# Layer tail of a two-attention block: projections, normalisations and cross attention issued one tile of tokens at a time

### Which function is being tuned?

```python
sa = merge_heads(attention(split_heads(q), split_heads(k), split_heads(v)))
sa = sa @ sa_out_w.T + sa_out_b                  # o1
x = queries + sa
xn = layernorm(x, ln2_g, ln2_b)                  # norm 1, t2
cq = split_heads(xn @ cq_w.T + cq_b)             # q2
ca = merge_heads(attention(cq, ck, cv))          # s2, tp2, pv2, out2, ta2
x = x + ca @ co_w.T + co_b                       # o2
xn = layernorm(x, ln3_g, ln3_b)                  # norm 2, t3
x = x + (gelu(xn @ w1.T + b1) @ w2.T + b2)       # up, down
```

### What was edited?

Tail steps are issued for one tile at a time. The first half of the first output projection (features 0 to 127, `o1a`) and its transposes move ahead, into and behind the last attention steps, and the second half adds to it in PSUM. Cross attention is done in four units of 616 columns (two halves of the heads by two tiles), with its scores in banks 0 to 3. The residual sum, statistics and norm of the tiles alternate; the bias additions on GpSimd get plan entries of their own; the matmuls on zeros are fewer.

```diff
@@ constants @@
-LAG2 = 2
+WARM = RING + 1
+SUMS = ("o1a", "o1", "o2")
+TAIL = (2, 3, RING, RING + 2)
+CROSS = (RING, RING + 1, RING + 2)
...
@@ make_plan @@
-            23: [("k2", 1)], 28: [("mask", 0), ("split2", 0)], 29: [("mask", 1), ("split2", 1)]}
+            23: [("k2", 1)], 27: [("ta1", 0, 0)], 28: [("mask", 0), ("split2", 0), ("ta1", 0, 1)], 29: [("mask", 1), ("split2", 1)]}
...
-    plan += [("pv1", UNITS1 - 1), ("warm", "out1", 3), ("out1", NQUAD - 1), ("warm", "ta1", 3)]
-    plan += [("ta1", c) for c in range(KC)] + [("warm", "o1", 3)]
-    for n, name in ((1, "o1"), (2, "o2")):
-        for i in range(OT):
-            plan += [(name, i), ("stats", n, i, i + 1), ("rstd", n, i, i + 1)]
-        plan += [("norm", n, 0, OT)] + ([("gelu",)] if n == 2 else [("split2", 2), ("split2", 3)])
-        plan += [("bvec", f) for f in range(FC // 2 * (n - 1), FC // 2 * n)]
-        plan += [("warm", f"t{n + 1}", 8)] + [(f"t{n + 1}", c) for c in range(KC)] + [("warm", f"t{n + 1}b", 4)]
-        if n == 1:
-
-            steps = [(g, i) for g in range(NQUAD) for i in range(OT)]
-            plan += [("q2", 0), ("q2", 1)]
-            for m in range(len(steps) + LAG2):
-                plan += [("s2", *steps[m])] if m < len(steps) else []
-                plan += [("tp2", *steps[m - LAG2])] if m >= LAG2 else []
-                plan += [("pv2", 0)] if m == LAG2 + len(steps) // 2 + 1 else []
-            plan += [("pv2", 1), ("out2", 0), ("warm", "out2", 2), ("out2", 1)]
-            plan += [("warm", "ta2", 3)] + [("ta2", c) for c in range(KC)] + [("warm", "o2", 3)]
+    plan += [("o1a", 0), ("pv1", UNITS1 - 1), ("o1a", 1), ("out1", NQUAD - 1), ("warm", "ta1", 3)]
+
+    plan += [("ta1", 1, 0), ("ta1", 1, 1), ("warm", "o1", 2), ("o1", 0), ("o1", 1)]
+    plan += [("bn", 1, 0), ("mv", 1, 0), ("rstd", 1, 0, 1), ("bn", 1, 1), ("norm", 1, 0, 1), ("mv", 1, 1), ("rstd", 1, 1, 2)]
+    plan += [("bvec", f) for f in range(FC // 2)] + [("warm", "t2", 2), ("t2", 0, 0), ("t2", 0, 1), ("norm", 1, 1, 2)]
+    plan += [("bias", 1, 0), ("bias", 1, 1), ("split2", 2), ("split2", 3), ("warm", "q2", 2), ("q2", 0, 0), ("q2", 0, 1)]
+    plan += [("t2", 1, 0), ("t2", 1, 1), ("s2", 0, 0), ("s2", 0, 1), ("q2", 1, 0), ("q2", 1, 1), ("s2", 1, 0)]
+    plan += [("tp2", 0, 0, 0), ("tp2", 0, 0, 1), ("s2", 1, 1), ("tp2", 0, 1, 0), ("tp2", 0, 1, 1), ("pv2", 0)]
+    plan += [("tp2", 1, 0, 0), ("tp2", 1, 0, 1), ("out2", 0), ("tp2", 1, 1, 0), ("tp2", 1, 1, 1), ("pv2", 1)]
+    plan += [("ta2", 0, 0), ("ta2", 0, 1), ("warm", "out2", 1), ("out2", 1), ("o2", 0), ("ta2", 1, 0), ("ta2", 1, 1), ("warm", "o2", 2)]
+    plan += [("o2", 1), ("gelu",), ("bn", 2, 0), ("mv", 2, 0), ("rstd", 2, 0, 1), ("bn", 2, 1), ("mv", 2, 1), ("rstd", 2, 1, 2)]
+    plan += [("norm", 2, 0, 1), ("norm", 2, 1, 2), ("bias", 2, 0), ("bias", 2, 1)]
+    plan += [("bvec", f) for f in range(FC // 2, FC)] + [("warm", "t3", 4), ("t3", 0, 0), ("t3", 0, 1), ("warm", "t3b", 3)]
+    plan += [("t3", 1, 0), ("t3", 1, 1), ("warm", "up", 4)]
...
@@ last_reader @@
-        return "dve" if w[1] >= NQUAD // 2 and w[2] else "act"
-    if w[0] == "rows1" and w[1]:
+        return "dve" if w[1] and w[3] else "act"
+    if w[0] == "rows1" and w[1] or w[0] == "q2" and w[1]:
         return "act"
+    if w[0] == "ta1" and w[1] == 0:
+        return "dve"
     if w[0] == "bvec":
-        return "dve" if w[1] == FC - 1 else None
+        return "dve" if w[1] % (FC // 2) == FC // 2 - 1 else None
...
@@ banks @@
+                elif kind == "s2":
+                    BANKS[w] = [2 * w[2], 2 * w[2] + 1]
+                elif kind == "down":
+                    BANKS[w] = [w[1]]
+                elif place > last_wide:
+                    banks = CROSS if first_cross < place < last_cross else TAIL
+                    BANKS[w] = [banks[turn % len(banks)]]
+                    turn += 1
...
@@ TensorE @@
-                if kind in ("o1", "o2"):
+                if kind in ("o1a", "o1"):
+                    c = 0 if kind == "o1a" else 1
+                    pe.wait_ge(*READ["ta1", c, i])
+                    return mm(ps[:, 0:DIM], ownT[:, 0, c, out], w_so[:, c, :], start=(c == 0), stop=(c == 1))
...
-                    g, n = w[1], w[1] * QUAD // NHEAD
-                    pe.wait_ge(*READ["q2", n])
-                    pe.wait_ge(masked2, n + 1)
-                    return mm(ps[:, 0:QUAD * CTX], Q2[:, n, out],
-                              K2h[:, g * QUAD:(g + 1) * QUAD, :].rearrange("p h k -> p (h k)"), start=True, stop=True)
+                    tile = slice(w[1] * P, (w[1] + 1) * P)
+                    pe.wait_ge(*READ["q2", w[1], i])
+                    pe.wait_ge(masked2, i + 1)
+                    for q in range(HALVES2):
+                        g = HALVES2 * i + q
+                        ins = mm(ps[:, q * BLK:q * BLK + QUAD * CTX], Q2[:, i, tile],
+                                 K2h[:, g * QUAD:(g + 1) * QUAD, :].rearrange("p h k -> p (h k)"), start=True, stop=True)
+                    return ins
...
@@ ScalarE @@
-                    step = w[1] * OT + i
-                    act.wait_ge(below2_ready, step + 1)
-                    act_fn(below2[:, step, :], below2[:, step, :], ACT.Exp, scale=SCALE).then_inc(exp2_ready, 1)
+                    unit_no = w[1] * HALVES2 + i
+                    act.wait_ge(below2_ready, unit_no + 1)
+                    below = below2[:, HALVES2 * unit_no:HALVES2 * (unit_no + 1), :]
+                    act_fn(below, below, ACT.Exp, scale=SCALE).then_inc(exp2_ready, 1)
...
@@ VectorE @@
-                    step, heads = w[1] * OT + i, ps[:, 0:QUAD * CTX].rearrange("p (h k) -> p h k", h=QUAD)
+                    unit_no = w[1] * HALVES2 + i
+                    heads = ps.rearrange("p (q x) -> p q x", q=HALVES2)[:, :, 0:QUAD * CTX].rearrange("p q (h k) -> p q h k", h=QUAD)
+                    top = top2[:, unit_no].rearrange("p (q h) -> p q h", q=HALVES2)
+                    below = below2[:, HALVES2 * unit_no:HALVES2 * (unit_no + 1), :].rearrange("p q (h k) -> p q h k", h=QUAD)
                     dve.wait_ge(*SIDE[w])
-                    vec.tensor_reduce(top2[:, step, :], heads, AX.X, ALU.max).then_inc(top2_ready, 1)
-                    dve.wait_ge(top2_ready, step + 1)
-                    return vec.tensor_tensor(below2[:, step, :].rearrange("p (h k) -> p h k", h=QUAD), heads,
-                                             top2[:, step, :].unsqueeze(2).to_broadcast([P, QUAD, CTX]), ALU.subtract)
+                    vec.tensor_reduce(top, heads, AX.X, ALU.max).then_inc(top2_ready, 1)
+                    dve.wait_ge(top2_ready, unit_no + 1)
+                    return vec.tensor_tensor(below, heads, top.unsqueeze(3).to_broadcast([P, HALVES2, QUAD, CTX]), ALU.subtract)
...
+                elif w[0] == "bn":
+
+                    n, t = w[1:]
+                    total = (f"o{n}", t)
+                    dve.wait_ge(bias_added, (n - 1) * OT + t + 1)
+                    dve.wait_ge(*SIDE[total])
+                    vec.tensor_tensor(X[:, t, :], ring(total)[:, 0:DIM], X[:, t, :], ALU.add).then_inc(dve_read, 1)
+                    dve.wait_ge(*READ[total])
+                    vec.bn_stats(stats[:, t, :], X[:, t, :]).then_inc(stat_ready, 1)
+                elif w[0] == "mv":
+
+                    n, t = w[1:]
+                    dve.wait_ge(stat_ready, STAT_NO[n, t])
+                    vec.bn_aggr(mv[:, t, :], stats[:, t, :]).then_inc(mv_ready, 1)
+                    dve.wait_ge(mv_ready, STAT_NO[n, t])
+                    vec.tensor_scalar(var[:, t:t + 1], mv[:, t:t + 1, 1], EPS, None, ALU.add).then_inc(var_ready, 1)
```

More of the change, by code:

```diff
@@ L174 @@
 TO_ACT = ("v1", "v2", "t1", "up", "k2", "rk0", "rk1", "rq1")
-TO_DVE = SPLITS + ROWS + OUTS + ("v0", "max0", "max1", "half1", "s2", "o1", "o2", "t3", "down")
+TO_DVE = SPLITS + ROWS + OUTS + ("v0", "max0", "max1", "half1", "s2", "t3", "down")
 HALVES2 = 2
@@ L268, in xattn_kernel @@
         K2h = sb("K2h", [P, HEADS, CTX])
-        top2 = sb("top2", [P, NQUAD * OT, QUAD])
+        top2 = sb("top2", [P, OT * HALVES2, HEADS // HALVES2])
         Vst0 = sb("Vst0", [P, HEADS, VCOLS])
@@ L347, in xattn_kernel @@
                     reads[reader] += 1
-                    BANKS[w], BEFORE[w], READ[w] = [RING + 1], [], (dve_read, reads[reader])
+                    BANKS[w], BEFORE[w], READ[w] = [WARM], [], (dve_read, reads[reader])
+                    holder[WARM] = READ[w]
                     continue
@@ L375, in xattn_kernel @@
                 if kind == "s2":
-                    READ[w] = (below2_ready, w[1] * OT + w[2] + 1)
+                    READ[w] = (below2_ready, w[1] * HALVES2 + w[2] + 1)
                 else:
@@ L403, in xattn_kernel @@
                 OUT_NO[w] = len(OUT_NO)
+            if kind == "warm":
+                WARM_FREE[w] = [holder[WARM]] if WARM in holder else []
+            if kind == "bvec" and w not in BANKS:
+                BEFORE[w] = [holder[WARM]]
+            if kind in SUMS:
```

(117 more changed lines are left out.)

21 lines of the change are left out of this document (11 added, 10 removed).

### What does the profiler show before the change?

How to read it: one execution, slowest core, us unless ns; L and a number is a source line. 1 busy time by engine, 2 the same in 40 slices (tenths; PEclk the granted TensorE clock), 3 DMA queues, 4 the chain that set the end, 5 groups by cost and what they waited for, 6 DMA issues and landing times.

```text
span 184.5 us, 3476 instructions; the slowest of 8 cores (183.1 to 184.5 us)
## 1 busy us (share of the span) xinstructions
PE 172.1 (93%) x1161; PEld 102.8 (56%) x1165; DVE 113.9 (62%) x247; ACT 102.3 (55%) x196; POOL 37.6 (20%) x70
## 2 busy tenths in 40 slices
PE   7999899999997999999899999998989989799992
PEld 2567566646525556355554444454438656386992
DVE  5436668756673596887968889600625397454840
ACT  3054228776886656244668878799930268241710
POOL 7100010222054020000000000194902820014000
PEclk9999999999999999999999999999999999999999
DMA  5576930000000004473433944200000000000001
GB/s 117 151 159 174 242 119 4 4 7 4 5 11 12 0 2 145 113 147 110 113 60 73 280 169 147 82 5 0 4 0 0 0 0 4 0 0 0 4 7 52
DMA packets 7912, 11.64 MB, mean 63 GB/s; under 512 B 504, under 2 KB 5048, under 8 KB 7896
## 3 DMA queue, kind: packets, MB, share of 16 engines
q1 hardware_dynamic: 7896, 11.43, 23.5%
HBM read 9.36 MB, written 1.84 MB: 61 GB/s over the span
## 4 chain that ended last, share of the span: by engine, by line
PE 70%; DVE 19%; ACT 5%; issue 4%; DMA 1%; DVEq 0%; ACTq 0%
PE PS L766 11%; PE PS L562 10%; DVE na_half L973 8%; PE PS L777 8%; PE PS L567 5%; PE PS L728 5%; PE PS L646 4%; PE PS L685 4%; PE PS L716 3%; PE PS L696 3%; PE PS L627 3%; PE PS L634 3%; PE PS L669 3%; DVE parts L926 3%; PE PS L572 2%
## 5 line engine op out<-in xcount | busy, mean ns | idle before, releaser
L973 DVE TENSOR_REDUCE na_half<-PS 128x2 f32<-128x1024 f32 x32 | 38.7, 1223 | 5.4 <-PE PS L685 5.1
L898 ACT ACTIVATE prob<-PS 128x512 f32<-128x512 f32 x64 | 34.3, 596 | 6.7 <-PE PS L728 6.4
L766 PE MATMUL PS<-prob,Vst 128*32 128x256 f32 (+2 forms) x352 | 30.9, 429 | 1.6 <-DVE prob L951 0.9
L646 PE MATMUL PS<-parts,selects 128*128 128x512 f32 (+2 forms) x80 | 20.2, 380 | 0.6 <-DVE parts L926 0.6
L1120 POOL CAST mp<-na 128x16 fp32r<-128x16 f32 (+1 forms) x12 | 2.3, 194 | 86.5 <-issue 41.3
L818 ACT ACTIVATE parts<-PS,first 128x512 fp32r<-128x512 f32 (+2 forms) x12 | 7.1, 591 | 21.5 <-PE PS L562 21.5
L896 ACT ACTIVATE prob<-PS 77x512 f32<-77x512 f32 x32 | 17.5, 588 | 2.3 <-PE PS L716 1.8
L777 PE MATMUL PS<-quiet 128*128 128x512 bf16 x53 | 15.8, 433 | 1.5 <-DVE quiet L1011 1.2
L728 PE MATMUL PS<-Qh,QK 64*128 64x256 f32 x128 | 16.1, 328 | 0.6 <-issue 0.5
L728 PEld LDWEIGHTS PS<-Qh,QK 64*128 64x128 f32 x128 | 9.8, 185 | 12.2 <-ACT prob L898 7.9
L926 DVE SCALAR_TENSOR_TENSOR parts<-PS,first,parts 128x512 fp32r<-128x512 f32 (+2 forms) x12 | 7.6, 629 | 14.3 <-ACT parts L818 14.3
(11 more groups left out here) (99 smaller groups left out, 265.9 us busy)
## 6 DMA issues: line engine op xcount, KB each, us to landing
k_rows<-parts SPq DMA_DIRECT2D x6, 256.0 KB
QK<-k_rows SPq DMA_DIRECT2D x4, 384.0 KB, 5.8
late<-in_late SPq DMA_DIRECT2D x5, 256.0 KB, 4.2
xT<-in_xT SPq DMA_DIRECT2D x2, 512.0 KB, 6.0
X<-in_x SPq DMA_DIRECT2D x2, 512.0 KB, 6.2
xT<-in_w SPq DMA_DIRECT2D x2, 512.0 KB, 7.6
normedT<-in_w SPq DMA_DIRECT2D x1, 1024.0 KB, 6.8
w_sa<-in_saw SPq DMA_DIRECT2D x1, 768.0 KB, 9.0
```

What stands on the lines that cost most here:

```text
L646: ins = mm(ps[:, j * count:(j + 1) * count], sel(first_pair + j, which), parts[:, n % CHUNKS, part, 0:count], start=(part == 0), stop=(par ...
L766: ins = mm(out, weight, moving, start=(kt == 0), stop=(k != 1 or kt == KT - 1))
L898: ins = act_fn(prob1[:, u % PROBS1, n:QUAD:2, :], ps.rearrange("p (h t) -> p h t", h=2), ACT.Exp, scale=SCALE)
L973: return vec.tensor_reduce(na_half[:, g % 2, tb, :, n, tile], ps.rearrange("p (s k) -> p s k", s=2), AX.X, ALU.max, negate=True)
```

### How fast was the old version?

| what | value |
|---|---|
| median of 3 runs (lowest to highest) | 186.47 us (186.23 to 186.53) |
| the profiled execution, its own time | 186.28 us |
| its span on the slowest core | 184.5 us |
| TensorE busy | 172.1 us (93%), weight loads 102.8 us |
| VectorE, ScalarE, GpSimd busy | 113.9, 102.3, 37.6 us |
| chain of waits: TensorE, VectorE, ScalarE | 70%, 19%, 5% |
| matmuls on zeros on the chain from 133.8 us on | 15.8% of that stretch |
| granted TensorE clock, all 40 slices | full, 0.9 or more |

### What happened to the run time?

The edit cost 5.5% of the run time.

| | median (lowest to highest) | ratio to before, 95% interval |
|---|---|---|
| before | 186.35 us (186.09 to 186.53) | |
| after | 196.45 us (196.24 to 197.17) | 1.055 [1.052, 1.058] |

The change costs 10.1 us. The page of the profiled execution after (its time 197.17 us) has what the page before had nowhere: slices in which the granted clock (`PEclk`, in tenths) is 5 to 7.

A forecast was written before the change was run, and what follows sets the result against it. The prediction took no engine as full and the tail as a chain of handovers, so order decides. Its terms, 2.7 us less, 5.9 more and 1.6 less, made 1.6 us longer: 188.1 us, range 186.3 to 189.8.

The forecast's parts named there:

- the granted clock: TensorE in the tail: idles twice for over 2 us with fewer zeros; a lower clock would only add, no size given.
- Cross attention: First reduction to end of last values product: 17.6 us against 11.7 before, a loss of 5.9 us.
- the eight transposes: Cross attention, after unit (1,0): the successor's scores stand behind eight transposes, costing another 0.7 us.
- The gain at the start: Up to the first cross unit: VectorE begins it near 144.7 instead of 147.36 us, 2.7 us earlier.
- the first 1.0 us: First residual sum: starts about 1.0 us earlier, with two projection passes left per tile instead of four.
- The gain at the end: Last values product to first feed-forward matmul: about 8.9 us instead of 10.5, 1.6 less, as tile 0's projection hides.

### Why was the prediction wrong?

The forecast was 188.1 us with a range to 189.8; it came out at 196.45. The direction was right, the size was not: six tenths of the loss come from a term that the sum did not have, and the rest is the longer chain of handovers, 3.9 us where 1.6 was forecast.

**The main cause of the outcome is TensorE's clock.** With the order of the changed kernel left as it is and 35 matmuls on zeros put into its waits, the clock stayed at 2.4 GHz on all cores and the time fell from 196.45 to 190.27 us: 6.2 of the 10.1 us, at the least, since about 0.4 us of the 190.27 are zeros put in too many. In the changed kernel TensorE waits several times for ScalarE and VectorE with nothing to do; on the slowest core 0.01 us of work in 0.80 us, 0.36 in 2.80, 1.04 in 3.50 and 0.18 in 1.70 each stood ahead of a stretch granted 0.50 to 0.58, four in all. Transposes, scores, values and the remaining zeros then took twice as long: the 32 passes of a values product 1.94 us instead of 1.08. Of the Trainium skill, "TensorE: Matmul & The Clock Gate", section "What's actually happening", says that the low rate is the default and that activity releases it; the traces agree, with 0.50 behind the waits and 1.00 where zeros fill them. The cost is not the same on every core, and the slowest counts. From the end of self attention to the first GELU the kernel with the 35 zeros took 38.8 to 38.9 us on every core; the changed kernel took 41.3 and 41.5 us on the two cores with two such stretches, 42.6 on the one with three, and 45.4 to 45.5 on the five with four.

**The step that failed is the granted clock, which the sum put at nothing.** The prediction saw that TensorE would idle twice for over 2 us with fewer zeros (2.54 and 2.66 us in the trace), and said that a lower clock "would only add"; it gave that no term, and its range had no room for it. The term was the largest of all. It is not the only miss: with the clock held the kernel took 190.27 us, which is still above the range, because the gains forecast at the start and at the end mostly did not come. The kernel before had shown a full clock in every slice, with its matmuls on zeros on the chain of waits; they could have been read as what holds the clock. Taking 15 of them out of the kernel before, with no other edit, cost 1.9 us (188.22 against 186.34) and brought a stretch at half clock on three cores of the profiled execution.

**Cross attention, forecast 5.9 us longer: nearly right in size and in mechanism.** From the first reduction to the last values product, at full clock, it took 16.05 us instead of 10.62, 5.4 more. ScalarE took over the second tile's queries behind an exponential that waited for VectorE, and VectorE then idled for 2.61 us (forecast 2.5); behind the eight transposes, forecast at 0.7, it idled for 0.28. With the queries taken over first, that idle time fell to 0.23 us and the time by 2.4 us, 190.27 to 187.85. The other 3.1 us remain in that order (13.68 against 10.62); up to 0.45 of it are zeros put in too many. They lie at the end: the first reduction to the last took 5.32 us instead of 7.02, but from there to the last values product it was 8.36 instead of 3.60. In that stretch, as forecast, tile 0's values wait for two copies (1.06 us), and tile 1's transposes stand in TensorE's order behind those values; no run moved them, so what each costs stays open.

**The gain at the start, forecast 2.7 us: 2.0 at full clock, and 0.85 of it given back first.** The first residual sum came 0.94 us and the first cross unit another 1.09 us sooner. The forecast gave the first 1.0 us to two passes instead of four, which by its own figure are 0.5 us; the rows of the slowest cores have 0.40 in the passes (0.81 us from their start to the sum, against 1.21) and 0.55 ahead of them, where fewer transposes and half as wide copies are waited for, so that size was met partly by luck. And with the moved half projection and its transposes self attention ended 0.85 us later; the prediction had no term for them. With the clock held and the queries first, putting the half back made the kernel 0.4 us faster (187.85 to 187.43).

**The gain at the end, forecast 1.6 us: none** (12.62 against 12.63 us at full clock). Tile by tile, the matmuls on zeros ahead of the transposes write to the bank of the hidden biases and so wait for VectorE to read it, which its order puts behind both norms: 1.53 us of waiting on the slowest core. With those zeros in another bank, and the eight left out that only filled this wait and the same one after the first norm, the stage was 1.7 us shorter on the cores that kept the clock. The kernel was only 1.1 us faster, as single cores again lost it.

Together at full clock: 0.85 later, 2.0 less, 5.4 more, 0 at the end is 4.2 us at the first GELU, against 3.9 us in the time and 1.6 in the forecast; the clock brings the rest. With the clock held, the queries first and the zeros out of the biases' bank the kernel was at 186.75 us, 1.002 [1.001, 1.004] of before, no faster. That kernel still had the half projection moved ahead; no run put it back as well.

### What carries over to other kernels?

Where a profile shows the full clock and matmuls on zeros on its chain, treat them as a part that holds the clock: a change that removes some of them, or adds waits on TensorE, needs a term for half rate in its sum (here 6.2 us), and that term can be larger than the longer handovers themselves (here 3.9 us). Splitting a step to overlap it needs every engine's own order to let the second part pass the first (2.4 us here): walk each engine's list by itself, the takeover copies above all. Look at what stands behind the last unit as well: with units of double size, and one tile behind the other, it was 8.36 us instead of 3.60; no run tells the two apart. A filler must not share a bank, and so a wait, with real data.

### What did the runs show of the hardware that was not expected?

- The same program at the same point of the plan lost the clock on some cores and not on others: from 142 to 146 us core 0 was granted 1.00 and core 3 0.57. No row shows what decides it. With it the cores of one execution differ by 5.2 us (190.1 to 195.3) where those of the kernel before differed by 1.4.
- Cores 2 and 3 ran their second feed-forward product at 0.81, which is neither of the two levels, and cores 0 and 1 of the same die at 1.00. On core 3 it took 6.58 us; before the change the same product had taken 5.91, so 0.7 us of that core's span comes from this rate. "TensorE: Matmul & The Clock Gate" of the Trainium skill, section "Seeing it yourself", tells of a third state of 13/16 for a whole die under load; the 0.81 agrees, the whole die does not.

```profile
186.00:192.50 6.50, 6.47 (x49) 6.26 (x47) 1.72 (x5) 0.48 (x1) 0.00 (x0) 0.81 0.06 20
```

- The second tile's norm on VectorE took 0.92 us at 174.67, with GpSimd's bias addition starting 0.04 us later, and the first tile's 0.41 us with GpSimd not adding. The extra 0.5 us stands ahead of VectorE's read of the hidden biases, so it is a part of the 1.53 us that TensorE waits there. Ahead of the cross attention the same pair of instructions shows both lengths. In the changed kernel (core 0, first two lines) the addition had started 0.53 us before the norm, and the norm took 0.40 us; with the zeros in the values bank (core 4, last two lines) they started together, and it took 0.92. "SBUF — State Buffer" of the Trainium skill, section "Who interferes with whom", says that the two engines share a pair of ports that one of them holds for a whole instruction. The 0.92 us agrees with it; the 0.40 us, begun 0.19 us before the addition's recorded end, does not.

```profile
142.53 0.72 POOL L1200 TENSOR_TENSOR X<-X,bc 128x256 f32<-128x256 f32 x1
143.06 0.40 DVE L1122 TENSOR_SCALAR A<-X,mv,rstd 128x256 f32<-128x256 f32 x1
...
142.31 0.92 DVE L1132 TENSOR_SCALAR A<-X,mv,rstd 128x256 f32<-128x256 f32 x1
142.35 0.73 POOL L1210 TENSOR_TENSOR X<-X,bc 128x256 f32<-128x256 f32 x1
```
